# A chunked state-space scan: token sums and block-diagonal inputs by transfer, chunk states in one block, copies of B and C on ScalarE

### What is the reference?

```python
Xc = (Xh * dt[..., None]).reshape(b, c, CH, NH, P)
dA = (dt * A).reshape(b, c, CH, NH).transpose(0, 3, 1, 2)
A_cum = jnp.cumsum(dA, axis=-1)
Lmat = jnp.exp(_segsum(dA))
Y_diag = jnp.einsum('bclhn,bcshn,bhcls,bcshp->bclhp', Ccn, Bcn, Lmat, Xc)
decay_states = jnp.exp(A_cum[..., -1:] - A_cum)
states = jnp.einsum('bclhn,bhcl,bclhp->bchpn', Bcn, decay_states, Xc)
...
_, prev_states = jax.lax.scan(step, init, (states_c, decay_c))   # new = decay * carry + states
state_decay = jnp.exp(A_cum)
Y_off = jnp.einsum('bclhn,bchpn,bhcl->bclhp', Ccn, prev_states, state_decay)
Y = (Y_diag + Y_off).reshape(b, t, NH, P) + D[None, None, :, None] * Xh
y = Y.reshape(b, t, I) * jax.nn.silu(gate)
y = y * jax.lax.rsqrt(jnp.mean(y * y, -1, keepdims=True) + EPS) * norm_weight
out = jnp.einsum('bti,hi->bth', y, out_proj_w)
```

### What was edited?

It has four parts. (1) The sums by channel: instead of four products and an Exp out of PSUM, four transfers a tile read each head's row of sums from DRAM eight times over straight into the tile et, and Exp works in place. (2) xbd is filled by 16 transfers a tile from SBUF to SBUF, each 32 partitions by 128 elements, instead of 16 copies on ScalarE; to make each row one piece, xdt is written, and xbd kept, in another order, so that the product's weight operand now takes every 16th element. (3) The products of the two chunk states (two for each) are issued together, after the first product with the carried state, where before each pair stood behind its own product with the carried state. (4) The four copies of B and C go from VectorE to ScalarE. The sync engine's order changes with it: sums for two tiles ahead, the input, the sums by channel and the blocks for the next tile, and then the four blank stores.

```diff
 # sync engine
             def load_sums(n, q):
-                sp.dma_start(cum[:, q], cum_t[bass.ds(n, 1)].rearrange("a h t -> (a h) t")).then_inc(s[f"cum_loaded{q}"], 16)
                 for ch in range(CT):
...
+            def load_token_sums(n, q):
+                sp.wait_ge(s["out_done"], done(n, 2))
+                for b in range(XB):
+                    rows = cum_t[b, bass.ds(n, 1)].rearrange("a h t -> (a h) t")
+                    sp.dma_start(et[:, q, b * TILE:(b + 1) * TILE],
+                                 rows[:, None, :].to_broadcast([NH // XB, P, TILE])).then_inc(s[f"et_loaded{q}"], 16)
+            def spread(n, q):
+                sp.wait_ge(s["x_dt"], done(n))
+                sp.wait_ge(s["y_diag"], done(n, 2))
+                for ch in range(CT):
+                    for h in range(HQ):
+                        sp.dma_start(xbd[CH * h:CH * h + CH, q, ch, h, :],
+                                     xdt[CH * ch:CH * ch + CH, q, HG * P * h:HG * P * h + HG * P]).then_inc(s[f"spread{q}"], 16)
-            def tile_round(n, q, ahead=True):
+            def tile_round(n, q, ahead=2):
+                if ahead > 1:
+                    sp.wait_ge(s["d3"], done(n))
+                    load_sums(n + 2, q)
                 sp.wait_ge(s["xl"], done(n, 2))
                 sp.dma_start(xin[:, q], x_tiles[:, bass.ds(n, 1), :].rearrange("p a b -> p (a b)")).then_inc(s[f"x_loaded{q}"], 16)
+                if ahead > 0:
+                    load_token_sums(n + 1, 1 - q)
+                    spread(n + 1, 1 - q)
                 for j in range(4):
                     sp.dma_start(blank_rows[bass.ds(4 * n + j, 1)].rearrange("a p r -> (a p) r"),
                                  kept["fill"][0:112].rearrange("p a b -> p (a b)")).then_inc(s["filled"], 16)
-                if ahead:
-                    sp.wait_ge(s["d3"], done(n))
-                    sp.wait_ge(s["e_sum"], done(n))
-                    load_sums(n + 2, q)
 # TensorE
-            def token_sums(n, q):
-                pe.wait_ge(s["x_dec"], done(n))
-                for b in range(XB):
-                    last = nc.tensor.matmul(pd[:, b * 128:(b + 1) * 128], c["spread"][0:NH, b * 128:(b + 1) * 128],
-                                            cum[:, q], start=True, stop=True)
-                last.then_inc(s["e_sum"], 1)
...
-                                                xbd[:, q, ch, g, :], m[:, q, ch, g, :], start=False,
+                                                xbd[:, q, ch].rearrange("p h (c g) -> p (h c) g", g=HG)[:, :, g], m[:, q, ch, g, :], start=False,
...
+            def chunk_states(n, q, ahead):
+                pe.wait_ge(s["x_dec"], done(n))
+                if ahead > 0:
+                    pe.wait_ge(s["e2"], done(n + 1))
+                    pe.wait_ge(s["e3"], done(n + 1))
                 for b in range(2):
-                    ch, rows = 2 * b + j, slice(CH * (2 * b + j), CH * (2 * b + j) + CH)
-                    last = nc.tensor.matmul(ring[j][NS * b:NS * b + NS, :], bn[rows, q, :], xdec[rows, q, :],
-                                            start=True, stop=True)
-                last.then_inc(s[f"s{j}"], 1)
+                    for j in range(2):
+                        rows = slice(CH * (2 * b + j), CH * (2 * b + j) + CH)
+                        last = nc.tensor.matmul(ring[j][NS * b:NS * b + NS, :], bn[rows, q, :], xdec[rows, q, :],
+                                                start=True, stop=True)
+                        if b == 1:
+                            last.then_inc(s[f"s{j}"], 1)
 # TensorE's order in a tile
-                token_sums(n, q)
...
-                states(n, q, 0, ahead)
+                carried(n, q, 0)
+                chunk_states(n, q, ahead)
                 if ahead > 0:
                     c_times_b(n + 1, 1 - q)
                 if ahead > 1:
                     project_xbc(n + 2, 0)
-                states(n, q, 1, ahead)
+                carried(n, q, 1)
 # ScalarE
+            def move_bc(n, q):
+                ...
+                    nc.scalar.activation(cx[NS * b:NS * b + NS, q, :, b, :], ct, ACT.Copy)
+                    last = nc.scalar.activation(brep[NS * b:NS * b + NS, q],
+                                                bt[:, :, None, :].to_broadcast([NS, 2, HQ, CH]), ACT.Copy)
-            def spread(n, q):
-                for ch in range(CT):
-                    for h in range(HQ):
-                        src = xdt[CH * ch:CH * ch + CH, q, :].rearrange("p (g h c) -> p g h c", h=HQ, c=P)[:, :, h, :]
-                        last = nc.scalar.activation(xbd[CH * h:CH * h + CH, q, ch, :, P * h:P * h + P], src, ACT.Copy)
-            def token_exps(n, q):
-                act.wait_ge(s["e_sum"], done(n))
-                act.wait_ge(s["out_done"], done(n, 2))
-                nc.scalar.activation(et[:, q], pd[:], ACT.Exp).then_inc(s["e_exp"], 1)
+            def token_exps(n, q, it):
+                act.wait_ge(s[f"et_loaded{q}"], 16 * XB * it + 16 * XB + LEAD)
+                nc.scalar.activation(et[:, q], et[:, q], ACT.Exp).then_inc(s["e_exp"], 1)
...
                     conv_tanh(n + 1)
+                    layer_input(n, q, it)
+                    move_bc(n + 1, 1 - q)
                     gate_tanh(n + 1, 1 - q)
                     keep_b(n + 1, 1 - q)
-                    spread(n + 1, 1 - q)
-                layer_input(n, q, it)
 # VectorE (move_bc taken out of its order)
-                    nc.vector.tensor_tensor(out[:, q].rearrange("p (h c) -> p h c", c=P), px,
-                                            f[:, :, None].to_broadcast([128, NH, P]), ALU.mult).then_inc(s[sem], 1)
+                    if sem == "x_dt":
+                        nc.vector.tensor_tensor(out[:, q].rearrange("p (h c g) -> p g h c", h=HQ, c=P),
+                                                px.rearrange("p (g h) c -> p g h c", h=HQ),
+                                                f.rearrange("p (g h) -> p g h", h=HQ)[:, :, :, None].to_broadcast([128, HG, HQ, P]),
+                                                ALU.mult).then_inc(s[sem], 1)
```

More of the change, by code:

```diff
@@ L86, in _ @@
                 sp.sem_clear(sem)
-SCAN_SIGNALS = ("proj_x0 proj_xbc proj_gate tap0 tap0_older0 tap0_older1 conv0 tap1 tap1_older0 tap1_older1 conv taps_halo conv_tanh xbc gate_tanh gate turned_x turned_bc moved_bc b_kept "
+SCAN_SIGNALS = ("proj_x0 proj_xbc proj_gate tap0 tap0_older0 tap0_older1 conv0 tap1 tap1_older0 tap1_older1 conv taps_halo conv_tanh xbc gate_tanh gate turned_x turned_bc moved_bc b_kept spread0 spread1 "
                 "cb_done cb_masked cum_loaded0 cum_loaded1 "
-                "d0 d1 d2 d3 e0 e1 e2 e3 m0 m1 m2 m3 x_dt x_dec spread y_diag e_sum e_exp y_off0 y_off1 "
+                "d0 d1 d2 d3 e0 e1 e2 e3 m0 m1 m2 m3 x_dt x_dec y_diag et_loaded0 et_loaded1 e_exp y_off0 y_off1 "
                 "s0 s1 decayed0 state0 decayed1 state1 "
@@ L104, in prepare @@
     early = ("ident", "minus_half", "ln_w", "w_dt", "dt_bias", "a_log", "later", "whole0", "whole1")
-    late = ("w_xbc", "w_gate", "conv_b", "conv_w", "until32q", "until", "spread", "ones", "w_out", "norm_w", "skip")
+    late = ("w_xbc", "w_gate", "conv_b", "conv_w", "until32q", "until", "ones", "w_out", "norm_w", "skip")
     later = [name for name in src if name not in early + late]
@@ L402, in scan @@
 def scan(nc, s, c, res, kept, x_tiles, x_rows, cum_rows):
-    cum_t = cum_rows.rearrange("h (n t) -> n h t", t=TILE)
+    cum_t = cum_rows.rearrange("(b h) (n t) -> b n h t", b=XB, t=TILE)
     cum_l = cum_rows.rearrange("(g h) (n c l) -> n c h g l", h=HQ, c=CT, l=CH)
@@ L432, in scan @@
         by_end, by_begin = kept["by_end"], kept["by_begin"]
-        cum = sb("cum", [NH, 2, TILE])
         et = sb("et", [128, 2, CI])
@@ L479, in tile_round @@
                                  kept["fill"][0:112].rearrange("p a b -> p (a b)")).then_inc(s["filled"], 16)
-                if ahead:
-                    sp.wait_ge(s["d3"], done(n))
-                    sp.wait_ge(s["e_sum"], done(n))
-                    load_sums(n + 2, q)
             load_sums(0, 0)
             load_sums(1, 1)
+            load_token_sums(0, 0)
+            spread(0, 0)
             with sp.Fori(0, NT // 2 - 1) as it:
@@ L489, in _ @@
                     tile_round(2 * it + q, q)
-            tile_round(NT - 2, 0, ahead=False)
-            tile_round(NT - 1, 1, ahead=False)
+            tile_round(NT - 2, 0, ahead=1)
+            tile_round(NT - 1, 1, ahead=0)
             sp.wait_ge(s["filled"], 16 * 4 * NT + LEAD)
@@ L522, in turn @@
                 nc.tensor.transpose(pb[:, 0:128], xbc[:, XB, :], c["ident"][:]).then_inc(s["turned_bc"], 1)
-                pe.wait_ge(s["e_exp"], done(n, 1))
+                pe.wait_ge(s["x_dec"], done(n, 1))
                 for b in range(XB):
@@ L537, in decay_sums @@
             def decay_sums(n, q, chunks, use):
```

(91 more changed lines are left out.)

### What does the profiler show before the change?

How to read it: one execution, slowest core, us unless ns; L and a number is a source line. 1 busy time by engine, 2 the same in 40 slices (tenths; PEclk the granted TensorE clock), 3 DMA queues, 4 the chain that set the end, 5 groups by cost and what they waited for, 6 DMA issues and landing times. The chain is left out here.

```text
span 1658.8 us, 43050 instructions
## 1 busy us (share of the span) xinstructions
PE 1403.1 (85%) x11690; PEld 1107.7 (67%) x11691; DVE 1088.4 (66%) x4493; ACT 783.0 (47%) x2158; POOL 501.7 (30%) x520
## 2 busy tenths in 40 slices
PE   4758999999999999946767760499999999999797
PEld 3636777777777777733444440488888888888686
DVE  2337888888888888746888872266666666666122
ACT  3536677677677677522323210145454545455011
POOL 6200000000000000013577776444444444444000
PEclk9978999999999999857978875699999999999899
DMA  4213343343343344311332332466566556664685
GB/s 148 85 35 99 125 139 107 116 147 106 108 141 121 108 133 130 105 52 54 101 115 100 109 109 91 150 175 186 180 180 186 176 176 182 180 182 146 230 304 191
DMA packets 126309, 228.32 MB, mean 138 GB/s; under 512 B 38194, under 2 KB 83892, under 8 KB 126132
## 3 DMA queue, kind: packets, MB, share of 16 engines
q1 hardware_dynamic: 69488, 132.92, 25.5%
q0 software_dynamic: 20352, 57.37, 9.4%
q10 hardware_dynamic: 36420, 37.44, 8.4%
HBM read 102.21 MB, written 125.44 MB: 137 GB/s over the span
## 5 line engine op out<-in xcount | busy, mean ns | idle before, releaser
L1564 POOL DMA_INDIRECT y_rows<-p_y,p_to x228 | 218.7, 959 | 263.7 <-ACT p_y L1723 137.0
L1614 PE MATMUL p_y<-p_w,p_hT 88*128 x912 | 234.9, 379 | 0.0
L744 POOL TENSOR_TENSOR small<-small,c_minus_half 128x1 f32<-128x1 f32 x32 | 30.4, 949 | 628.5 <-DVE small L857 628.5
L1358 POOL DMA_INDIRECT x_rows<-row,scatter_to x192 | 188.9, 984 | 99.9 <-issue 56.5
L1697 ACT ACTIVATE p_th<-p_h 128x176 f32<-128x176 f32 x230 | 73.1, 318 | 300.7 <-DVE p_picked L1651 184.6
L1596 PE MATMUL p_h<-p_w,p_xT 128*128 x920 | 191.2, 331 | 12.7 <-issue 4.9
L693 ACT ACTIVATE xbd<-xdt 32x128 f32<-32x128 f32 x512 | 157.1, 307 | 39.6 <-DVE xdt L804 34.1
L1667 DVE SCALAR_TENSOR_TENSOR p_h<-p_th,p_h 128x176 f32<-128x176 f32 x230 | 77.7, 338 | 146.5 <-ACT p_th L1697 145.0
L1596 PEld LDWEIGHTS p_h<-p_w,p_xT 128*128 128x128 f32 x920 | 138.7, 191 | 39.2 <-issue 32.5
L1614 PEld LDWEIGHTS p_y<-p_w,p_hT 88*128 88x128 f32 x912 | 154.9, 190 | 12.4
L758 DVE SCALAR_TENSOR_TENSOR acc<-xw,c_conv_w,acc 128x128 f32<-128x128 f32 x480 | 142.9, 348 | 26.7 <-ACT acc L660 22.2
(11 more groups left out here) (250 smaller groups left out, 2850.3 us busy)
## 6 DMA issues: line engine op xcount, KB each, us to landing
x_rows<-fill SPq DMA_DIRECT2D x128, 479.5 KB, 5.1
p_xe<-x_rows ACTq DMA_DIRECT2D x234, 137.0 KB
p_y<-y_rows SPq DMA_DIRECT2D x32, 768.0 KB, 5.1
p_w<-in_w SPq DMA_DIRECT2D x128, 176.0 KB
p_x<-in_x SPq DMA_DIRECT2D x16, 512.0 KB, 3.8
xin<-in_x SPq DMA_DIRECT2D x32, 128.0 KB, 2.1
out<-p_res ACTq DMA_DIRECT2D x8, 512.0 KB, 3.2
y_rows<-p_y,p_to POOLq DMA_INDIRECT x228
```

Source lines behind the costliest of these rows:

```text
L1358: nc.gpsimd.indirect_dma_start(tok["x_rows"], bass.IndirectOffsetOnAxis(ap=tok["scatter_to"][:, r, t, k:k + 1], axis=0), tok["row"][:, r, ...
L1564: pool.indirect_dma_start(y_rows, bass.IndirectOffsetOnAxis(ap=to[:, q], axis=0), ys[:, q], None)\
L1614: last = nc.tensor.matmul(ps_y[q % 2][:, 0:H], hT[:, q % 2, k * TILE:(k + 1) * TILE], w2[:, bass.ds(buffer, 1), k * H:(k + 1) * H].rearran ...
```

### How long did it take before?

| | before |
|---|---|
| median of 3 runs | 1661.26 us |
| the profiled execution: its time, its span | 1660.69 us, 1658.8 us |
| scan | from about 111 us to about 690 us |
| one tile in the scan (the same product at 402.48 and, 16 tiles later, 690.50) | 18.0 us |
| stretch 300 to 560 us: PE / DVE / ACT busy | 258.15 / 227.78 / 184.26 of 260.00 us |
| the same stretch: granted TensorE clock, DMA share | 1.00, 0.38 |
| copies of B and C on VectorE, 18 tiles (300 to 620 us) | 10.3 + 6.9 us |
| the 16 copies a tile into xbd on ScalarE, 18 tiles | 85.0 us |

### Faster or slower?

New time over old: 1.1023, so slower.

The changed kernel takes 1829.81 us, the median of 4 runs (1826.8 to 1833.75), against 1660.05 us before: a ratio of 1.1023, 95% interval 1.1006 to 1.104, so some 170 us slower. The profiled execution has a span of 1831.9 us.

A forecast was written before the change was run, and what follows sets the result against it. The sync queue was to bound the scan: 4.8 + 0.6 + 3.4 + 7.6 + 2.4 = 18.8 us, about 19.0 with register work, against 18.0 before; +31 us over about 31 tiles gave 1692 us, range 1635 to 1735.

The forecast's parts named there:

- The queue becomes the bound: Sync engine's queue in the scan: issuing sets the tile, 1.0 us more on each of about 31 tiles; slower 0.68.
- The block transfers at 0.47 us each: Sync queue in the scan: 16 fixed-address block copies come every 0.47 us whatever their size, 7.6 us a tile.
- The eight sum loads: Sync queue in the scan: a pair of sum loads comes every 1.20 us, so eight take 4.8 us a tile.
- the channel loads: Sync queue in the scan: four channel loads at about 0.6 us each make 2.4 us a tile.
- the stores: Sync queue in the scan: the four blank stores take 3.4 us of issue a tile.
- The strided weights hide under the queue: TensorE's products within chunks: weights read at 64-byte stride, unpriced, stay hidden unless they cost over 2 us a tile.
- 16.6 us a tile without the queue's load: Scan tile: if transfers issue in 0.3 us or less, TensorE and VectorE set 16.6 us, 1617 us total; faster 0.27.
- The four state products: TensorE in the scan: if all four run side by side, one of two blocks goes, about 1.07 us a tile.
- the 1.16 us of channel sums: TensorE in the scan: the sums by channel leave it, 1.16 us a tile.

### Why the direction was right and the size was wrong

**The main cause.** The change puts 16 transfers of 16 KB a tile on the sync engine's one queue, and each takes 0.63 us to issue, 10.1 us of a tile that had been 18.0. With the new layout still in, the kernel took 1829.8 us with the 16 transfers, 1688.5 us with eight (half of the blocks left at zero), 1828.1 us with 16 of half the bytes, and 1660.6 us with ScalarE's copies in their stead. The kernel before took 1660.1, 1662.9, 1662.9 and 1661.5 us beside them. So 169 us belong to moving the blocks by transfer, as much as the whole loss, and it is the number of issues that counts and not their bytes. Beside that, the layout costs 37.4 us (1660.6 against 1623.2 us), and the rest of the change, the channel sums by transfer, the merged states, the copies of B and C on ScalarE and the new orders, saves 38.4 us (1661.5 against 1623.2 us); what each part of that rest saves was not told apart. These are differences between successive runs, so they add up to the loss by construction.

**"The queue becomes the bound": right.** In the changed kernel the queue issues without a break, and its lines fill 23.55 us, the length of a tile. Busy shares say nothing of it: TensorE, VectorE and ScalarE all got idler.

**The block transfers at 0.47 us each: this is the step that failed.** The prediction took them, as transfers with fixed addresses, to come every 0.47 us, and summed the queue to 18.8 us a tile, 19.0 with 0.2 for register work. It was 23.55 us. The block transfers, from SBUF to SBUF in the scan's loop, took 0.63 us each, 10.3 us with the gap behind them for 7.6: the largest error, 2.7 us. The eight sum loads took 6.15 us for 4.8, the channel loads 3.0 for 2.4, the stores 3.6 for 3.4. The sum loads are late because they now stand right behind the blank stores: their first two took 1.08 and 1.18 us where later ones took 0.34 and about 0.6, and with the stores on GpSimd all eight took 4.8 to 4.9 us again. In all that is 4.55 us a tile too little, 141 us over 31 tiles; the forecast missed by 138.

The 0.47 us came from loads of constants from DRAM long before the scan, and not even these are alike. The same list goes on:

```profile
47.38 0.63 SPq L155 DMA_DIRECT2D c_expert<-in_expert  x1
...
48.90 1.28 SPq L155 DMA_DIRECT2D c_key<-in_key  x1
```

So fixed addresses alone don't give a price. That the bytes of a transfer don't matter held for the block transfers: 16 KB or 8 KB, 0.63 us.

**The rings were left out.** The sum took the queue as a throughput alone. That was not the miss, since in the changed kernel the queue never waits. But the issues also lie on a ring: scaled input, 16 issues, landing, products within chunks, turn, next scaled input, 21.0 us in the run with the blank stores issued by GpSimd, 11.2 of them issues. Taking the stores (3.6 us of issue a tile) off the queue therefore gave only 4 us in all, 1825.4 us. Three more things held this run back: the sync engine's transfers issued more slowly beside GpSimd's, ScalarE still waited up to 11.3 us for its input in about one of two tiles, and some 12 of the 24 us that the scan gained in the profiled execution were lost behind GpSimd's last stores. Eight fewer block issues, which shorten both queue and ring by 5.0 us, gave 141 us, or 4.6 us a tile.

The Trainium skill ("DMA: Bandwidth & Descriptors", section "Issuing engines are not separate DMA queues") says that transfers started from different engines share the same 16 DMA engines, and that using several saves only the time to initiate, "which is usually small relative to the DMA itself". Here that time was not small: 0.63 us of issue against 1.8 us from issue to landing, sixteen in a row with the landings overlapped.

**The strided weights hide under the queue: right, and then they were the second loss.** Under the full queue they can't be seen. With the blocks copied by ScalarE the layout cost 37.4 us (1660.6 against 1623.2 us): a tile's products within chunks took 2.45 for 1.56 us, a weight load 160 for 110 ns, and VectorE's strided write 1018 for 692 ns. The Trainium skill ("SBUF — State Buffer", section "Door 1: The DMA port swizzle") says that accesses within a 16-byte line run at full bandwidth and each step to a new line pays, so that float32 can stride up to four elements for free. The stride of 16 elements here is beyond that and the trace agrees in direction: 1.6 times as long for this group.

**16.6 us a tile without the queue's load: nearly right, in part by luck.** The prediction took TensorE and VectorE to need 16.6 us a tile if the transfers cost nothing, 1617 us in all, with the new layout in and priced at nothing. With ScalarE copying the blocks in the old layout a tile took 17.0 us and the kernel 1623.2 us, but in the new layout 18.1 us and 1660.6 us. So the sum fits a kernel without the 1.2 us of the layout. A kernel with cheap block transfers was not run. The four state products do share one block of 1.08 us, and the 1.16 us of channel sums leave TensorE.

**What the waits suggested.** In the changed kernel ScalarE waits 6.6 us a tile for its input ahead of the copies that TensorE needs. With the input taken after these copies, as before the change, the kernel took 1825.8 us: the wait went elsewhere, onto the blocks. Nor does TensorE's clock set the pace, 0.86 in the scan where it was 1.00: the queue issues without a break, whatever TensorE does. TensorE sat idle 4 to 5 us once a tile; with eight transfers, where its longest wait was 2.3 us, the clock was back at 1.00.

### What carries over to other kernels?

Count the issues of a queue per round and price each from rows of the same kind, source and place in the loop; a queue has no busy share on the page of the profile, and its own timeline shows that it is full. Before moving small copies to transfers, compare 0.63 us of issue with the copy itself (0.31 us on ScalarE), and check both the queue's total and the ring from the data's birth to its use. A layout that makes a transfer contiguous has a price on the engines that write and read it: here 37.4 us, as much as the rest of the change had saved.

### What did the runs show of the hardware?

- The issue of an SBUF-to-SBUF transfer of 32 partitions took 0.63 us on the sync engine whether a partition's row had 512 or 256 bytes, while the loads of the sums, in the same loop, took 0.34 and 0.57 us. Why these kinds differ was not tried.
- Issues right behind four stores of 479.5 KB took 1.08 and 1.18 us instead of 0.34 and 0.57 (0.62 and 1.22 us one tile earlier); with the stores on GpSimd's queue, issues on the sync engine's queue slowed in one of two tiles (0.45 to 1.84 us for the input).
- State products on four different groups of 32 rows, two to each half of the output, took 1.08 us for four, where two had taken 1.07.
- TensorE reading 32 float32 columns of weights 64 bytes apart took 160 ns a weight load, and 110 ns side by side, both at a granted clock of 1.00; VectorE writing 128x512 float32 at that stride took 1018 ns for 692.
